# AdaLN feed-forward on eight cores: unit 0 of the weights loaded as fp32 over a hardware queue, its means ahead of the bias

## The chip, the cores and the metric

The kernel runs on the 8 cores of one Trainium2 chip. Each core computes 256 of the 2,048 rows and reads all the weights. The time of a run is the device time of the slowest core, in microseconds (us).

## What is computed

The reference, cut to what matters (the weights' straight-through term adds nothing to the value):

```python
def _L0_cond_ref(x, subjects, weights, bias):
    w = weights[subjects]
    b = bias[subjects]
    out = jnp.einsum('bct,bcd->bdt', x, w)
    out = out + b[:, :, None]
    return out
...
wb = w.astype(jnp.bfloat16)
wg = wb.reshape(-1, group_size)
scale = jnp.clip(jnp.mean(jnp.abs(wg), axis=-1, keepdims=True), 1e-08, None)
q = jnp.clip(jnp.round(wg / scale), -1.0, 1.0)
qs = (q * scale).reshape(w.shape).astype(w.dtype)
...
w1 = _ternary_weight(W_fc, GROUP)
h = jnp.einsum('bsd,hd->bsh', x, w1)
h = jnp.square(jax.nn.relu(h))
hn = _rms_norm(h)
w2 = _ternary_weight(W_proj, GROUP)
return jnp.einsum('bsh,dh->bsd', hn, w2)
...
x = x + _L0_ffn_ref(_L0_cond_ref(x, itok_B_0_7, L0_cond_weights, fside_8xS_0), L0_ffn_W_fc, L0_ffn_W_proj)
```

`x` is 32 x 64 x 512, a core has 4 of the 32 batches. The hidden width is 2,048, a group of weights 64.

## The kernel before

The 2,048 hidden columns are cut into 8 pairs of 256 columns (`NP`). Each pair has an `fc` unit and a `proj` unit of the weights, so there are 16 units (`NU`) of 128 x 1024 elements, 512 KB each in fp32. `unit_order` sets their order; unit 0 is the `fc` unit of pair 0.

**Transfers.** SP issues `small` (subject numbers and bias rows, L208) and `x` (L209). ScalarE issues `cond`, the condition weights of all subjects (L242). GpSimd issues the 16 units (L218): such a transfer converts fp32 to bf16 on its way into `w_raw`. Unit 0 is issued ahead of four small index constants, the others behind them.

**A unit's way.** VectorE clears the sign bits into `w_abs` (`absolute`, L309). TensorE multiplies by a block matrix, which gives every element the mean of its group (`means`, L450). ScalarE rounds that out of PSUM into `level` (`round_level`, L246). VectorE forms a code from weight and level (`code`, L315 and L318), ScalarE turns it into a digit of -1, 0 or 1 through a tanh (`digits`, L250), and VectorE multiplies digit and level into the fp32r weights (`final`, L324 or L327). All engines' programs are written out by hand; each waits on semaphores that the others count up. The means run three units ahead of the products (`AHEAD`).

**The front.** VectorE builds constants, then from `small` a one-hot matrix of the subjects, from it `bias_rhs` (8 x 256, the bias of the core's four batches; L382), and splits it into two fp32r parts `bias_hi` and `bias_lo` (L385, L387). Then it picks each batch's condition weights: a product with the one-hot matrix (L393), three halvings (L396, L399, L404), of which the last gives `cond_w`. Behind that stand `absolute(0)`, `code(0)`, `absolute(1)`, `y_low(0)`.

TensorE runs 13 products on zeros (L498), then the bias into both banks of `acc_ps` by four fp32r products with a matrix of ones (L503), then the means of unit 0, then y, the conditioned input, as 8 fp32 products of `x` and `cond_w` on top of the bias (L513), then the means of units 1 and 2. ScalarE takes the high part of y out of PSUM (`y_high`, L281), VectorE the low part (`y_low`, L346); both go into the first product.

**The loop** goes over the units: an `fc` unit is followed by the first product of its pair (L464), a `proj` unit by the second (L478). ScalarE computes relu, square and fourth power of each pair's hidden values (L257 to L276). Six of the eight fourth powers are added up by a DMA that accumulates (`h_sum<-h`, L235), issued by GpSimd behind the units; each waits until the one before has landed. VectorE adds the last one (`last_fourth_power`, L333).

**The end.** TensorE sums the squares (`sum_squares`, L492) ahead of the second product of pair 6. VectorE and GpSimd form the reciprocal root, and after the second product of the last pair VectorE scales and adds `x` (L438); SP stores the rows in two halves (L212).

TensorE's front, as it stands in the code:

```python
pe.wait_ge(bias_step, 6)
pe.wait_ge(dve_consts, 9)
for bank in range(2):
    for part in (bias_hi, bias_lo):
        nc.tensor.matmul(acc_ps[:, bank, :], ones8_r[:, :],
...
pe.wait_ge(spread_step, 3)
means(0)
pe.wait_ge(cond_w_ready, 2)
pe.wait_ge(x_in, 16)
```

Of the kernel before, what the change touches and what calls it, by code (L numbers as in the profile page):

```python
# [5 lines left out]
F32 = mybir.dt.float32  # L6
F32R = mybir.dt.float32r
# [4 lines left out]
ALU = mybir.AluOpType  # L12
# [4 lines left out]
P = 128  # L17
# [25 lines left out]
def build_adaln_ffn(nc, x, small, cond, w_units, out):  # L43
    ROWS, T = x.shape
# [18 lines left out]
    WARM_UP = 13  # L63
# [19 lines left out]
    with ExitStack() as ctx:  # L83
        def sb(name, shape, dt):
            return ctx.enter_context(nc.sbuf_tensor(name, shape, dt))

        def sem(name):
            return ctx.enter_context(nc.semaphore(name))


        w_raw = sb("w_raw", [P, NU, UNIT], BF16)
        w_abs = sb("w_abs", [P, A_BUFS, UNIT], BF16)
# [40 lines left out]
        bias_hi = sb("bias_hi", [N_SUBJ, B, C], F32R)  # L133
        bias_lo = sb("bias_lo", [N_SUBJ, B, C], F32R)
        ones8 = sb("ones8", [N_SUBJ, P], F32)
        ones8_r = sb("ones8_r", [N_SUBJ, P], F32R)
# [25 lines left out]

        abs_ready = sem("abs_ready")
# [42 lines left out]
        @block.sync  # L206
        def _(sp):
            sp.dma_start(small_sb[:, :], small).then_inc(small_in, 16)  # L208
            sp.dma_start(x_sb[:, :, :], x_tiles).then_inc(x_in, 16)  # L209
            for m in range(MT):  # L210
                sp.wait_ge(rows_ready, m + 1)
                sp.dma_start(out[m * P:(m + 1) * P, :], x_sb[:, m, :]).then_inc(stored, 16)  # L212
            sp.wait_ge(stored, 16 * MT)

        @block.gpsimd
        def _(pool):
            def load(u):
                pool.dma_start(w_raw[:, u, :], w_units[u]).then_inc(w_in[u], 16)  # L218

            load(0)  # L220
# [6 lines left out]
            for u in range(1, NU):  # L227
                load(u)
# [12 lines left out]
        def _(act):  # L241
            act.dma_start(cond_all[:, :, :], cond).then_inc(cond_in, 16)  # L242
# [40 lines left out]

            round_level(0)
# [19 lines left out]
        def _(dve):  # L304
            def absolute(u):
                dve.wait_ge(w_in[u], 16)
                if u >= A_BUFS:
                    dve.wait_ge(mean_mm, u - A_BUFS + 1)
                nc.vector.tensor_scalar(w_abs[:, u % A_BUFS, :].bitcast(I16), w_raw[:, u, :].bitcast(I16), 0x7FFF, None,  # L309
                                        ALU.bitwise_and).then_inc(abs_ready, 1)  # L310
# [43 lines left out]
            for q in range(4):  # L354
# [7 lines left out]
            dve.wait_ge(dve_consts, 7)  # L362
            nc.vector.tensor_copy(ones8_r[:, :], ones8[:, :]).then_inc(dve_consts, 1)
# [20 lines left out]
            dve.wait_ge(bias_step, 4)  # L384
            nc.vector.tensor_copy(bias_hi[:, :, :], bias_rhs[:, :, :]).then_inc(bias_step, 1)  # L385
            dve.wait_ge(bias_step, 5)
            nc.vector.tensor_tensor(bias_lo[:, :, :], bias_rhs[:, :, :], bias_hi[:, :, :].bitcast(F32),  # L387
                                    ALU.subtract).then_inc(bias_step, 1)
# [8 lines left out]
                                    ALU.add).then_inc(cond_step, 1)  # L397
            dve.wait_ge(cond_step, 3)
# [7 lines left out]
            absolute(0)  # L406
# [35 lines left out]
        def _(pe):  # L442
# [43 lines left out]
            def sum_squares():  # L486
                pe.wait_ge(dve_consts, 8)
# [11 lines left out]
            pe.wait_ge(bias_step, 6)  # L499
            pe.wait_ge(dve_consts, 9)  # L500
            for bank in range(2):
                for part in (bias_hi, bias_lo):
                    nc.tensor.matmul(acc_ps[:, bank, :], ones8_r[:, :],  # L503
                                     part[:, :, :].rearrange("n b c -> n (b c)").unsqueeze(1).to_broadcast(
                                         [N_SUBJ, 2, ROWS]), start=(part is bias_hi), stop=False)
            pe.wait_ge(spread_step, 3)
            means(0)
            pe.wait_ge(cond_w_ready, 2)
# [80 lines left out]
```

## Time and profile before

| | |
|---|---|
| median of 2 runs | 69.49 us (69.48 to 69.5) |
| the profiled execution | 68.38 us |
| its longest span (core 5) | 66.6 us |
| its shortest span (core 7) | 63.5 us |
| busy on core 5: PE, DVE, ACT, POOL | 77%, 79%, 63%, 23% |
| queue of GpSimd's transfers (q0) | 55.8% of 16 engines' span |
| HBM read and written | 9.21 MB, 0.52 MB |

A span goes from a core's first instruction to its last; the time of the execution has about 1.8 us more. PE is TensorE (PEld its weight loads), DVE VectorE, ACT ScalarE, POOL GpSimd, SP SyncE; a q behind the name is the engine's sequencer, where transfers are issued. The granted clock is the share of 2.4 GHz that TensorE was given: 1.00 is 2.4 GHz, 0.50 is 1.2 GHz. All times in a timeline are microseconds from the start of the core's span. In a row, the part in square brackets is the idle time of the engine ahead of it, and what ended it. The profile records an fp32 product as two instructions.

### The profile page before, as it was taken

What the parts mean: (1) busy time and instruction counts of PE and PEld (TensorE: products, weight loads), DVE (VectorE), ACT (ScalarE), POOL (GpSimd) and SP (SyncE); (2) the same over time, 40 slices, a digit from 0 to 9 for tenths busy, and PEclk for the clock granted to TensorE, in tenths of its full rate; (3) what the DMA queues carried; (4) which work ended last, traced back from release to release, by engine and by line L of the source; (5) the groups of instructions that cost most, each with busy time, mean ns of one, the idle gap of its engine ahead of it and who ended that gap; (6) DMA issues with size and microseconds to landing.
All of it is one profiled execution on the core that took longest, in us unless ns stands there. A gap on an engine that the chain in (4) does not pass through costs nothing.

```text
span 66.6 us, 874 instructions; the slowest of 8 cores (63.5 to 66.6 us)
## 1 busy us (share of the span) xinstructions
PE 51.3 (77%) x281; PEld 39.6 (59%) x281; DVE 52.8 (79%) x105; ACT 42.2 (63%) x67; POOL 15.5 (23%) x32
## 2 busy tenths in 40 slices
PE   2997239990999979394997999799799880999800
PEld 1343039960998956193866878569597540977500
DVE  4659947499999988899999999999999934940350
ACT  2400002874979999999998997999999991000000
POOL 3999994000000005000005050310400500040000
PEclk9999997579999999999999999999999999955996
DMA  0799999999998999999501709063270071000034
GB/s 0 179 292 153 132 165 123 187 159 167 164 156 146 164 187 193 142 180 180 102 17 34 123 0 157 0 109 53 38 129 0 0 133 25 0 0 0 0 138 177
DMA packets 4020, 7.16 MB, mean 108 GB/s; under 512 B 560, under 2 KB 560, under 8 KB 4016
## 3 DMA queue, kind: packets, MB, share of 16 engines
q0 software_dynamic: 3168, 5.77, 55.8%
q1 hardware_dynamic: 704, 1.08, 5.2%
q10 hardware_dynamic: 144, 0.26, 1.3%
q8 instruction: 2, 0.03, 0.2%
q14 instruction: 2, 0.02, 0.1%
HBM read 9.21 MB, written 0.52 MB: 146 GB/s over the span
## 4 chain that ended last, share of the span: by engine, by line
DMA 23%; issue 20%; DVE 17%; ACT 17%; PE 15%; POOL 1%; POOLq 1%; DVEq 1%
DMA h_sum<-h 18%; PE z_ps L464 6%; DMA small_sb<-small 5%; PE mean_ps L450 4%; ACT z_relu L257 3%; ACT h_hi L270 3%; PE acc_ps L513 3%; ACT h L264 3%; ACT w_raw L250 3%; PE acc_ps L478 3%; DVE w_abs L309 2%; DVE w_raw L318 2%; DVE y_lo L346 2%; DVE cond_pick L393 2%; DVE w1t L324 2%
## 5 line engine op out<-in xcount | busy, mean ns | idle before, releaser
L250 ACT ACTIVATE w_raw<-w_raw 128x1024 int16<-128x1024 bf16 x16 | 16.8, 1056 | 1.6 <-DVE w_raw L318 1.6
L464 PE MATMUL z_ps<-y_hi,w1t 128*128 128x256 f32 x64 | 16.9, 301 | 0.0
L464 PE MATMUL z_ps<-y_lo,w1t 128*128 128x256 f32 x64 | 15.6, 282 | 0.0
L478 PE MATMUL acc_ps<-w2t,h_hi 128*128 128x512 f32 x32 | 14.4, 449 | 0.3 <-DVE w2t L324 0.3
L235 POOL DMA_DIRECT2D h_sum<-h x6 | 5.3, 884 | 37.3 <-DMA h_sum<-h 19.8
L478 PE MATMUL acc_ps<-w2t,h_lo 128*128 128x512 f32 x32 | 13.6, 424 | 0.0
L464 PEld LDWEIGHTS z_ps<-y_hi,w1t 128*128 128x128 f32 x64 | 12.1, 189 | 0.7
L246 ACT CAST level<-mean_ps 128x256 bf16<-128x256 f32 (+1 forms) x16 | 7.5, 467 | 7.7 <-PE mean_ps L450 7.5
L464 PEld LDWEIGHTS z_ps<-y_lo,w1t 128*128 128x128 f32 x64 | 12.0, 188 | 0.2
L318 DVE TENSOR_TENSOR w_raw<-w_raw,level 128x1024 uint16<-128x1024 uint16 x16 | 11.1, 693 | 0.6
L324 DVE TENSOR_TENSOR w1t<-w_raw,level 128x1024 fp32r<-128x1024 int16 x8 | 9.8, 1221 | 0.0
L218 POOL DMA_DIRECT2D w_raw<-w_units x16 | 8.7, 552 | 0.8 <-POOLq L570 0.8
L450 PE MATMUL mean_ps<-w_abs,spread_fc 128*128 128x256 bf16 x32 | 4.9, 285 | 4.1 <-DVE w_abs L309 4.1
L478 PEld LDWEIGHTS acc_ps<-w2t,h_hi 128*128 128x128 f32 x32 | 6.6, 207 | 2.3 <-issue 0.7
L450 PE MATMUL mean_ps<-w_abs,spread_proj 128*128 128x512 bf16 x16 | 4.8, 384 | 3.8 <-DVE w_abs L309 3.8
L478 PEld LDWEIGHTS acc_ps<-w2t,h_lo 128*128 128x128 f32 x32 | 6.6, 206 | 1.4
L324 DVE TENSOR_TENSOR w2t<-w_raw,level 128x1024 fp32r<-128x1024 int16 x6 | 7.3, 1220 | 0.0
L309 DVE TENSOR_SCALAR w_abs<-w_raw 128x1024 int16<-128x1024 int16 x16 | 6.7, 421 | 0.0
L450 PEld LDWEIGHTS mean_ps<-w_abs,spread_fc 128*128 128x128 bf16 x32 | 2.9, 105 | 5.9 <-DVE w_abs L309 2.7
L340 DVE TENSOR_TENSOR h_lo<-h,h_hi 128x512 fp32r<-128x512 f32 x8 | 5.5, 687 | 0.3 <-ACT h_hi L270 0.3
L264 ACT ACTIVATE h<-z_relu 128x512 f32<-128x512 f32 x8 | 5.1, 632 | 0.3
L315 DVE TENSOR_SCALAR level<-level 128x256 bf16<-128x256 bf16 (+1 forms) x16 | 4.1, 254 | 1.4 <-ACT level L246 1.4
(53 smaller groups left out, 50.9 us busy)
## 6 DMA issues: line engine op xcount, KB each, us to landing
w_raw<-w_units POOLq DMA_DIRECT2D x16, 256.0 KB, 15.0
h_sum<-h POOLq DMA_DIRECT2D x6, 256.0 KB, 3.3
x_sb<-x SPq DMA_DIRECT2D x1, 512.0 KB, 4.8
out<-x_sb SPq DMA_DIRECT2D x2, 256.0 KB, 2.1
cond_all<-cond ACTq DMA_DIRECT2D x1, 256.0 KB, 3.5
small_sb<-small SPq DMA_DIRECT2D x1, 35.0 KB, 3.3
```

Of the source, the lines that this page charges most:

```text
L218: pool.dma_start(w_raw[:, u, :], w_units[u]).then_inc(w_in[u], 16)
L235: pool.dma_start(flat(h4_sum, 0), flat(h4, k), accum_op=ALU.add).then_inc(h4_added, 16)
L246: nc.scalar.copy(level[:, u, 0:width(u)], mean_cols(u)).then_inc(level_rounded, 1)
L250: nc.scalar.activation(w_raw[:, u, :].bitcast(I16), w_raw[:, u, :], ACT.Tanh, scale=-CODE).then_inc(digit_ready, 1)
L264: nc.scalar.activation(flat(h, k), flat(z_relu, k), ACT.Square).then_inc(h_ready, 1)
L309: nc.vector.tensor_scalar(w_abs[:, u % A_BUFS, :].bitcast(I16), w_raw[:, u, :].bitcast(I16), 0x7FFF, None, ALU.bitwise_and).then_inc(abs_r ...
L318: nc.vector.tensor_tensor(w, w, shared_level(u).bitcast(I16), ALU.subtract).then_inc(code_ready, 1)
L324: nc.vector.tensor_tensor(weights_of(u), digit, shared_level(u), ALU.mult).then_inc(w_final, 1)
L340: nc.vector.tensor_tensor(flat(h_lo, k), flat(h, k), flat(h_hi, k).bitcast(F32), ALU.subtract).then_inc(h_lo_ready, 1)
L450: mm = nc.tensor.matmul(mean_cols(u), spread[:, :], w_abs[:, u % A_BUFS, t * width(u):(t + 1) * width(u)], start=(t == 0), stop=(t == n - 1))
L464: mm = nc.tensor.matmul(z_ps[:, k % 2, j, :], w1t[:, k, t, j * P:(j + 1) * P], part[:, t, :], start=(t == 0 and part is y_hi), stop=(t == ...
L478: mm = nc.tensor.matmul(acc_ps[:, m, :], part[:, k % HILO_BUFS, j, rows], w2t[:, k, j, :], start=(k == 0 and j == 0 and part is h_hi), sto ...
```

## The change

Unit 0 is loaded without conversion as fp32 into a new tile `w_first`, by SP, as its first transfer; ScalarE rounds it to bf16 into `w_raw` as its first computation, counted by the new semaphore `first_rounded`, on which `absolute(0)` waits. `x` stays SP's second transfer. `small` is issued by ScalarE, ahead of `cond`. GpSimd issues unit 1 where unit 0 was, and the rest behind the constants.

The bias is multiplied as fp32: two products of `ones8` and `bias_rhs` replace four, and the split into `bias_hi` and `bias_lo` and the conversion of the ones go. On TensorE the means of unit 0 stand ahead of the bias. On VectorE `absolute(0)` stands between the second and the third step of the condition weights. There are 14 warm-up products in place of 13.

```diff
-    WARM_UP = 13
+    WARM_UP = 14
...
+        w_first = sb("w_first", [P, UNIT], F32)
...
         @block.sync
         def _(sp):
-            sp.dma_start(small_sb[:, :], small).then_inc(small_in, 16)
+            sp.dma_start(w_first[:, :], w_units[0]).then_inc(w_in[0], 16)
             sp.dma_start(x_sb[:, :, :], x_tiles).then_inc(x_in, 16)
...
-            load(0)
+            load(1)
...
-            for u in range(1, NU):
+            for u in range(2, NU):
                 load(u)
...
         @block.scalar
         def _(act):
+            act.dma_start(small_sb[:, :], small).then_inc(small_in, 16)
             act.dma_start(cond_all[:, :, :], cond).then_inc(cond_in, 16)
...
+            act.wait_ge(w_in[0], 16)
+            nc.scalar.copy(w_raw[:, 0, :], w_first[:, :]).then_inc(first_rounded, 1)
             round_level(0)
...
             def absolute(u):
-                dve.wait_ge(w_in[u], 16)
+                if u == 0:
+                    dve.wait_ge(first_rounded, 1)
+                else:
+                    dve.wait_ge(w_in[u], 16)
...
-            dve.wait_ge(dve_consts, 7)
-            nc.vector.tensor_copy(ones8_r[:, :], ones8[:, :]).then_inc(dve_consts, 1)
...
-            dve.wait_ge(bias_step, 4)
-            nc.vector.tensor_copy(bias_hi[:, :, :], bias_rhs[:, :, :]).then_inc(bias_step, 1)
-            dve.wait_ge(bias_step, 5)
-            nc.vector.tensor_tensor(bias_lo[:, :, :], bias_rhs[:, :, :], bias_hi[:, :, :].bitcast(F32),
-                                    ALU.subtract).then_inc(bias_step, 1)
...
+            absolute(0)
             dve.wait_ge(cond_step, 3)
...
-            absolute(0)
             code(0)
...
-            pe.wait_ge(bias_step, 6)
-            pe.wait_ge(dve_consts, 9)
-            for bank in range(2):
-                for part in (bias_hi, bias_lo):
-                    nc.tensor.matmul(acc_ps[:, bank, :], ones8_r[:, :],
-                                     part[:, :, :].rearrange("n b c -> n (b c)").unsqueeze(1).to_broadcast(
-                                         [N_SUBJ, 2, ROWS]), start=(part is bias_hi), stop=False)
+            pe.wait_ge(dve_consts, 8)
             pe.wait_ge(spread_step, 3)
             means(0)
+            pe.wait_ge(bias_step, 4)
+            for bank in range(2):
+                nc.tensor.matmul(acc_ps[:, bank, :], ones8[:, :],
+                                 bias_rhs[:, :, :].rearrange("n b c -> n (b c)").unsqueeze(1).to_broadcast(
+                                     [N_SUBJ, 2, ROWS]), start=True, stop=False)
```

The start of TensorE's program before, from the warm-up to the means of units 1 and 2 (`mean_ps` holds the means, `acc_ps` bias and y):

```order
L498 MATMUL z_ps<-warm 128x512 x13
L503 MATMUL acc_ps<-bias_hi,ones_r 128x512
L503 MATMUL acc_ps<-bias_lo,ones_r 128x512
L503 MATMUL acc_ps<-bias_hi,ones_r 128x512
L503 MATMUL acc_ps<-bias_lo,ones_r 128x512
L450 MATMUL mean_ps<-w_abs,spread_fc 128x256 x4
L513 MATMUL acc_ps<-cond_w,x_sb 128x128 x8
L450 MATMUL mean_ps<-w_abs,spread_fc 128x256 x8
```

The same place of TensorE's program in the changed kernel:

```order
L496 MATMUL z_ps<-warm 128x512 x14
L449 MATMUL mean_ps<-w_abs,spread_fc 128x256 x4
L502 MATMUL acc_ps<-bias_rhs,ones 128x512 x2
L510 MATMUL acc_ps<-cond_w,x_sb 128x128 x8
L449 MATMUL mean_ps<-w_abs,spread_fc 128x256 x8
```

The bias stood ahead of the means of unit 0; it now stands between them and y.

VectorE before, from the bias to the first `y_lo` (`cond_pick` holds the condition weights that are picked):

```order
L382 TENSOR_TENSOR bias_rhs<-onehot,small_sb 8x256
L385 CAST bias_hi<-bias_rhs 8x256
L387 TENSOR_TENSOR bias_lo<-bias_rhs,bias_hi 8x256
L393 TENSOR_TENSOR cond_pick<-cond_all,onehot 128x1024
L396 TENSOR_TENSOR cond_pick<-cond_pick 128x2x256
L399 TENSOR_TENSOR cond_pick<-cond_pick 128x2x128
L404 TENSOR_TENSOR cond_w<-cond_pick 64x2x64 x2
L309 TENSOR_SCALAR w_abs<-w_raw 128x1024
L315 TENSOR_SCALAR level<-level 128x256
L318 TENSOR_TENSOR w_raw<-w_raw,level 128x1024
L309 TENSOR_SCALAR w_abs<-w_raw 128x1024
L346 TENSOR_TENSOR y_lo<-acc_ps,y_hi 128x512
```

VectorE at the same place in the changed kernel:

```order
L386 TENSOR_TENSOR bias_rhs<-onehot,small_sb 8x256
L392 TENSOR_TENSOR cond_pick<-cond_all,onehot 128x1024
L395 TENSOR_TENSOR cond_pick<-cond_pick 128x2x256
L315 TENSOR_SCALAR w_abs<-w_raw 128x1024
L399 TENSOR_TENSOR cond_pick<-cond_pick 128x2x128
L404 TENSOR_TENSOR cond_w<-cond_pick 64x2x64 x2
L321 TENSOR_SCALAR level<-level 128x256
L324 TENSOR_TENSOR w_raw<-w_raw,level 128x1024
L315 TENSOR_SCALAR w_abs<-w_raw 128x1024
L352 TENSOR_TENSOR y_lo<-acc_ps,y_hi 128x512
```

The two parts of the bias are gone, and the first `w_abs` has moved up two places, ahead of `cond_w`.

## Rows read from the trace of the kernel before

**Rows 1.** Spans of the cores: length and mean granted clock
```profile
core 2: 66.0 us, clock 0.948
...
core 5: 66.6 us, clock 0.939
```

**Rows 2.** The page, core 5: TensorE clock and DMA rate in 40 slices of 1.66 us
```profile
PEclk9999997579999999999999999999999999955996
...
GB/s 0 179 292 153 132 165 123 187 159 167 164 156 146 164 187 193 142 180 180 102 17 34 123 0 157 0 109 53 38 129 0 0 133 25 0 0 0 0 138 177
```

**Rows 3.** Timeline, core 5, front: start, length (us), engine, line, operation [idle before]
```profile
0.74 0.40 ACTq L242 DMA_DIRECT2D cond_all<-cond  x1
...
1.18 0.42 SPq L209 DMA_DIRECT2D x_sb<-x  x1
...
4.92 0.43 DVE L385 CAST bias_hi<-bias_rhs 8x256 fp32r<-8x256 f32 x1
...
5.73 1.20 DVE L393 TENSOR_TENSOR cond_pick<-cond_all,onehot 128x1024 f32<-128x1024 f32 x1
...
6.19 0.39 PE L503 MATMUL acc_ps<-bias_lo,ones_r 8*128 8x512 f32 x1
...
6.42 0.39 PE L503 MATMUL acc_ps<-bias_hi,ones_r 8*128 8x512 f32 x1
...
7.69 0.42 DVE L399 TENSOR_TENSOR cond_pick<-cond_pick 128x256 f32<-128x256 f32 x1
...
8.78 0.43 DVE L309 TENSOR_SCALAR w_abs<-w_raw 128x1024 int16<-128x1024 int16 x1
...
9.79 4.00 PE L513 MATMUL acc_ps<-cond_w,x_sb 128*128 128x128 f32 x16
...
12.44 1.06 ACT L250 ACTIVATE w_raw<-w_raw 128x1024 int16<-128x1024 bf16 x1
```

**Rows 4.** Timeline, core 2, front
```profile
11.39 0.43 DVE L309 TENSOR_SCALAR w_abs<-w_raw 128x1024 int16<-128x1024 int16 x1 [2.80 <-DMA w_raw<-w_units]
...
12.77 3.81 PE L513 MATMUL acc_ps<-cond_w,x_sb 128*128 128x128 f32 x16
...
15.48 0.69 DVE L346 TENSOR_TENSOR y_lo<-acc_ps,y_hi 128x512 fp32r<-128x512 f32 x1 [0.77 <-ACT y_hi L281]
```

**Rows 5.** Timeline, core 2, end
```profile
52.69 0.87 POOL L235 DMA_DIRECT2D h_sum<-h  x1 [3.06 <-DMA h_sum<-h]
...
56.75 0.69 DVE L333 TENSOR_TENSOR h_sum<-h_sum,h 128x512 f32<-128x512 f32 x1
...
62.09 1.41 DVE L438 SCALAR_TENSOR_TENSOR x_sb<-acc_ps,rinv,x_sb 128x512 f32<-128x512 f32 x2 [2.18 <-issue]
```

**Rows 6.** Timeline, core 5, end
```profile
52.37 0.87 POOL L235 DMA_DIRECT2D h_sum<-h  x1 [4.97 <-DMA h_sum<-h]
...
55.79 0.69 DVE L333 TENSOR_TENSOR h_sum<-h_sum,h 128x512 f32<-128x512 f32 x1 [1.88 <-DMA h_sum<-h]
...
56.63 1.02 PE L492 MATMUL mean_ps<-ones_col,h_sum 128*128 128x1 f32 x8 [2.00 <-DVE h_sum L333]
...
62.69 1.41 DVE L438 SCALAR_TENSOR_TENSOR x_sb<-acc_ps,rinv,x_sb 128x512 f32<-128x512 f32 x2 [3.72 <-issue]
```

**Rows 7.** DMA issues, core 5: KB, median us to landing
```profile
x_sb<-x SPq DMA_DIRECT2D x1, 512.0 KB, 4.8
...
cond_all<-cond ACTq DMA_DIRECT2D x1, 256.0 KB, 3.5
```

**Rows 8.** DMA issues, core 2, first 40 us
```profile
x_sb<-x SPq DMA_DIRECT2D x1, 512.0 KB, 6.5
```

**Rows 9.** The y product (L513), core 7, by stretch: busy us (records), granted clock, DMA
```profile
core 7: us, PE busy (x) PEld busy (x), PEclk, DMA share, GB/s
10.00:11.00 1.00, 1.00 (x6) 1.00 (x6) 0.50 0.88 115
...
12.30:13.30 1.00, 1.00 (x6) 1.00 (x5) 1.00 1.23 195
```

More of the change, by code:

```diff
@@ L132, in build_adaln_ffn @@
         bias_rhs = sb("bias_rhs", [N_SUBJ, B, C], F32)
-        bias_hi = sb("bias_hi", [N_SUBJ, B, C], F32R)
-        bias_lo = sb("bias_lo", [N_SUBJ, B, C], F32R)
         ones8 = sb("ones8", [N_SUBJ, P], F32)
-        ones8_r = sb("ones8_r", [N_SUBJ, P], F32R)
         mean_ps = ctx.enter_context(nc.psum_tensor("mean_ps", [P, MEAN_BANKS, BANK], F32))
@@ L161, in build_adaln_ffn @@
         y_lo_ready = sem("y_lo_ready")
+        first_rounded = sem("first_rounded")
         abs_ready = sem("abs_ready")
@@ L486, in sum_squares @@
             def sum_squares():
-                pe.wait_ge(dve_consts, 8)
                 pe.wait_ge(level_rounded, NU - MEAN_BANKS + NU % MEAN_BANKS + 1)
```

## Prediction, on record before the changed kernel ran

> **What bounds the kernel now.** I read the spans of all cores first, since the slowest core is the metric. Core 5 takes 66.6 us and core 2 66.0 us [rows 1]; these two are read side by side below, as they end late for different reasons. The profiled execution took 68.38 us, 1.8 us beyond its longest span, and 1.1 us less than the median of the runs shown, 69.49 us. I work out a difference of spans and take it off that median.
>
> The page's slices show the DMA rate and the granted TensorE clock [rows 2]. The transfers run from the second slice to the twentieth without a pause (some 33 us), and the clock of core 5 falls twice, around slices 7 to 9 and in slices 36 and 37, near the end.
>
> The timelines of the front come next. On core 5, VectorE works without a gap from `bias_hi` to the first `w_abs` at 8.78 us; the y product, behind the means of unit 0, starts at 9.79 [rows 3]. On core 2 the same `w_abs` starts at 11.39, after an idle 2.80 us that the load of unit 0 ended; its y product starts at 12.77 [rows 4]. So the late cores wait for unit 0's transfer, and the early one for VectorE's chain.
>
> From the y product on, core 2 is bound by VectorE: `y_lo` starts 2.71 us after it (15.48 against 12.77) [rows 4], and the addition of the last fourth power at 56.75 finds no wait in front of it [rows 5]. Addition minus y start is 44.0 us, and from the addition to the end of the span it is 9.2 us (66.0 - 56.75) [rows 1, 5]. A core that nothing else holds therefore ends 53.2 us after its y start.
>
> Core 5 is different. Its y product began 3 us earlier than core 2's, yet its addition starts at 55.79, after 1.88 us of waiting for `h_sum`, the DMA that accumulates the fourth powers; TensorE sat idle 2.00 us, and VectorE then waited 3.72 us for the last products, where core 2 waited 2.18 [rows 5, 6]. The difference, 1.54 us, is the second fall of the clock [rows 2]. Two limits lie beside each other, then: VectorE's work since y, and the queue of `h_sum` transfers that GpSimd issues behind the weights. GpSimd issues each only when the one before it has landed. On core 5 the last left at 52.37 and let the addition go at 55.79, 3.42 us later [rows 6]; on core 2 it left at 52.69, so the addition could start no sooner than 56.1 [rows 5]. It starts at 56.75: core 2 has 0.65 us to win before the second limit holds it.
>
> **VectorE's chain.** Two conversions go: `cond_pick` can start where `bias_hi` stood, 4.92 instead of 5.73, so -0.81 us [rows 3]. The conversion of the ones goes as well, and counts nothing, as VectorE waited for `small` afterwards. The first `w_abs` moves between two additions of `cond_pick` and costs 0.43 + 0.03 us there. `cond_w` ends at 8.75 now and would end at 8.75 - 0.81 + 0.46 = 8.40. `w_abs` itself would run from 6.88 (7.69 - 0.81) to 7.3 if its data is there.
>
> **Unit 0's load.** It becomes the first transfer of SP's queue, where `x` was second. `x`, of the same 512 KB, took 4.8 us from an issue at 1.18 on core 5 and 6.5 us on core 2 [rows 3, 7, 8]; issued at 0.75, where `small` was,, unit 0 lands at 5.6 to 7.3 us. ScalarE then rounds it. No row shows that form: VectorE passes over as many elements in 0.43 us (`w_abs`) and 1.20 us (`cond_pick`), which are my bounds, and I take ScalarE's own activation of 128x1024 elements, 1.06 us [rows 3]. Rounded at 6.7 to 8.4, the `w_abs` ends at 7.3 (core 5's chain decides) to 8.8 (the load decides), and `cond_w` at 8.4 to 9.9. Behind ScalarE's new wait stand only the level of unit 0, which needs it anyway. Behind the new wait of VectorE stand the last `cond_pick` addition and `cond_w`, and for them TensorE waits: that is the price on a core where the load is late, up to 1.5 us, still less than the wait that goes.
>
> `small` now leaves through ScalarE's queue at the same time as before, and `cond` behind it, 0.4 us later (one issue). It landed 3.5 us after its issue at 0.74 [rows 3, 7]; 4.7 us is before the 4.92 at which it is wanted, so 0, and up to 0.5 us with more traffic beside it. `x` goes behind 512 KB more. At the some 190 GB/s of the early slices [rows 2] this adds 2.7 us: landing at 8.3 on core 5 (1.18 + 4.8 = 6.0 before), 10.0 to 10.4 on core 2, each about 1 us ahead of its use below. At most it would add a whole flight, 4.8 to 6.5 us, and then `x` would be the last to come on every core.
>
> **TensorE.** The fourteenth warm-up product costs 0.2 us in a stretch where it waits anyway. Four fp32r products of the bias go, 0.23 us apart (6.19 to 6.42), and two fp32 ones come. The trace records an fp32 product twice: y is 8 in the program's order and 16 in the trace. So four records of 512 columns come. Below they cost what the four old ones did, 0.92 us. Above: y's 16 records of 128 columns take 3.81 us on core 2, 0.24 us each [rows 4], and as many fall into a microsecond at the granted clock 0.50 as at 1.00 [rows 9]; scaled by columns that is 0.96 each, 3.8 us together. But at half clock, 1.2 GHz, 0.24 us are 288 periods, at most 2.25 for a column; 512 columns take at most 1152 periods, 0.48 us at full clock. I take 1.9 us at full and 3.8 us at half clock. The Trainium skill, FP8 and Floating Point Precision, section TensorE Precision Notes, says that a true fp32 product makes four passes through the array; by it the two products are eight passes of 512 columns, and with the 0.23 us of a pass that row shows, 1.84 us. The trace's doubled record agrees as far as it goes.
>
> What is new is the place: the means of unit 0 stand ahead of the bias and the bias ahead of y, so the bias, which lay in a wait before, is now on the path. From the end of `w_abs` to the product behind the means it is 0.58 us on core 5 (9.21 to 9.79 [rows 3]) and 0.95 on core 2, whose clock was low (11.82 to 12.77 [rows 4]). Core 5: 7.3 + 0.6 + 1.9 = 9.8 (9.79 before): gain 0. Core 2: 8.8 + 0.6 + 1.9 = 11.3 (12.77 before): gain 1.4 us. At half clock, 0.95 + 3.8, y would start at 12.1 to 13.6.
>
> **What is left behind y.** The code of unit 0 comes earlier, and saves nothing: ScalarE turns it into digits only behind `y_high`, as before. From the same order follow the same 53.2 us. The GpSimd queue holds 15 units in place of 16, but as much is read in all. Unit 0's 256 KB at the 165 GB/s or so of the later slices [rows 2] are 1.6 us; if SP's transfer needs as much of the same 16 engines, the stream ends when it did. The Trainium skill, DMA: Bandwidth & Descriptors, section Issuing engines are not separate DMA queues, says that DMAs of different issuers run on the same 16 engines and interleave. By it moving the load gives no bandwidth, and the stream's end stays at the 33 us of the slices. I take 0.3 us earlier, from bounds of 0 and 1.6.
>
> **The sum.** Core 2 (span 66.0): y gives 1.4, of which the accumulation lets 0.65 through, and 0.3 as its queue is free earlier: 65.05 us. Core 5 (66.6): y gives 0, the queue 0.3: 66.3; if its clock holds at the end, 64.8. The slowest of eight lies between, and I take 65.8, 0.8 us less than 66.6: 69.49 - 0.8 = 68.7 us.
>
> **Rivals.**
> - *Both limits give way.* The stream on GpSimd's queue ends up to 1.6 us earlier, so the accumulations do too, and no clock falls at the end. For it: `x` on SP's queue came in without the 2.80 us that unit 0 kept core 2 waiting. Slowest 64.6, -2.0: 67.5 us. Chance 0.25.
> - *Nothing reaches the end.* Core 5 is held by accumulation and clock, neither of which the edit touches; or the bias falls into a half-clock stretch, and y starts at 12.1 to 13.6 against 12.77. Against: every late core loses its wait for unit 0. Slowest 66.6: 69.5 us. Chance 0.18.
> - *Slower: the gain turns into idle time of TensorE ahead of the sum of squares.* Where VectorE arrives earlier and the accumulation does not, TensorE waits as on core 5, 2.00 us, and the clock falls for the last products. On core 2 this costs 1.54: 56.1 + 9.2 + 1.54 = 66.9, +0.3: 69.8 us. It decides once such a core's VectorE is 2 us ahead of 56.1, a y start under 10.1 (54.1 - 44.0). On core 5 one accumulation also landed late: GpSimd waited 4.97 us for it, on core 2 3.06 [rows 5, 6]. The 1.9 us more on such a core would give 68.8, 71.7 us. Chance 0.12.
>
> **How the numbers follow.** Forecast 0.45 at 68.7, the rivals 0.25, 0.18 and 0.12. A measurement of this kernel tells about 2%, 1.4 us, from no change: 68.1 and 70.9. Faster by over 2%: nearly all of the first rival and a tenth of the forecast, 0.28. Slower: under half of the third, 0.05. Same: 0.67. The range 67.3 to 69.9 takes in the first two rivals and the nearer end of the third; the forecast's own is 68.1 to 69.2.
>
> **What would show it.** In the changed profile: `w_abs` of unit 0 at 6.9 to 8.4 on all cores, after no DMA wait, at most one for ScalarE; four bias records of 0.5 us between means and y; y at 9.8 to 11.3, the early cores unmoved; more cores whose last addition waits for `h_sum`. Wrong would be y over 12 on the late cores (bias at half clock, or `x` late), or first accumulations landing over 1 us earlier than before, with no wait at the last addition.

## The result, and the profile after

The changed kernel took 74.2 us (median of 11 runs, 73.82 to 75.33), the kernel before 69.3 us beside it (10 runs, 67.74 to 69.93): a ratio of 1.091, with a 95% interval of 1.083 to 1.100. It is slower: each of its runs lies above each of the kernel before. Some executions of every kernel are slower, with the cores of a die at a lower clock; the medians take in all executions and the ratios the fast ones alone, so a ratio (here 9%) can differ from the quotient of the medians (7%). The forecast was 68.7 us, with a chance of 0.05 for slower.

The profiled execution took 74.51 us. The spans of its cores, which went up to 66.6 us before [rows 1], with the mean granted clock:

```profile
core 0: 68.7 us, clock 0.916
core 1: 72.4 us, clock 0.905
core 2: 72.4 us, clock 0.903
core 3: 68.7 us, clock 0.901
core 4: 72.6 us, clock 0.883
core 5: 68.4 us, clock 0.925
core 6: 71.7 us, clock 0.904
core 7: 68.9 us, clock 0.918
```

Every core is later (the spans before went from 63.5 to 66.6), so this is no matter of one straggler. The front of core 4 in its timeline, to be laid beside [rows 3, 4]; L286 is the rounding of unit 0, L376 the first reader of `small`, L392 the first of `cond`, L502 the bias, L510 y:

```profile
6.82 1.04 ACT L286 CAST w_raw<-w_first 128x1024 bf16<-128x1024 f32 x1 [3.88 <-DMA w_first<-w_units]
7.00 0.16 DVE L376 CAST itok_f<-small_sb 8x4 f32<-8x4 int32 x1 [3.72 <-DMA small_sb<-small]
...
12.19 1.23 DVE L392 TENSOR_TENSOR cond_pick<-cond_all,onehot 128x1024 f32<-128x1024 f32 x1 [4.33 <-DMA cond_all<-cond]
13.45 0.69 DVE L395 TENSOR_TENSOR cond_pick<-cond_pick 128x512 f32<-128x512 f32 x1
14.06 0.42 DVE L315 TENSOR_SCALAR w_abs<-w_raw 128x1024 int16<-128x1024 int16 x1
...
14.62 1.01 PE L449 MATMUL mean_ps<-w_abs,spread_fc 128*128 128x256 bf16 x4 [8.32 <-DVE w_abs L315]
...
15.56 3.78 PE L502 MATMUL acc_ps<-bias_rhs,ones 8*128 8x512 f32 x4
...
19.27 4.10 PE L510 MATMUL acc_ps<-cond_w,x_sb 128*128 128x128 f32 x16
...
22.16 0.69 DVE L352 TENSOR_TENSOR y_lo<-acc_ps,y_hi 128x512 fp32r<-128x512 f32 x1 [4.80 <-ACT y_hi L281]
```

Two things stand out. Unit 0 is in at 6.82 and rounded at 7.86, and nobody takes it up before 14.06: VectorE waits first for `small`, then 4.33 us for `cond`, and the first `w_abs` is written behind that. And the bias takes 3.7 us of TensorE between the means and y, at a granted clock of 0.50 (the window from 15.60 to 19.30 us). The chain of waits of the same core, in order of time (start, length, what), puts these two first:

```profile
1.17 10.92 DMA cond_all<-cond
12.19 1.24 DVE cond_pick L392
...
14.62 1.01 PE mean_ps L449 x4
15.63 3.71 PE acc_ps L502 x4
19.34 2.18 PE acc_ps L510 x8
```

The page shows the clock and the transfers (issue to landing):

```profile
PEclk9999855555555599999999999999999999999999
...
w_first<-w_units SPq DMA_DIRECT2D x1, 512.0 KB, 6.1
x_sb<-x SPq DMA_DIRECT2D x1, 512.0 KB, 12.1
...
cond_all<-cond ACTq DMA_DIRECT2D x1, 256.0 KB, 10.9
small_sb<-small ACTq DMA_DIRECT2D x1, 35.0 KB, 6.2
```

`small`, 35 KB, takes as long as unit 0's 512 KB: 6.2 and 6.1 us. `cond`, which took 3.5 us before [rows 7], takes 10.9. A slice is 1.8 us, so the half clock lasts from about 9 to 25 us: means, bias and y all fall into it.

Read the same way from the timelines of all eight cores, in the order of the cores:

| us | before | after |
|---|---|---|
| `cond_pick` starts | 5.3 to 5.7 | 8.2, 10.4, 10.6, 8.2, 12.2, 7.9, 9.6, 8.4 |
| first `w_abs` starts | 9.7, 10.5, 11.4, 10.6, 9.1, 8.8, 10.9, 8.4 | 10.1, 12.2, 12.5, 10.1, 14.1, 9.8, 11.5, 10.3 |
| y starts | 10.7, 11.8, 12.8, 11.9, 10.5, 9.8, 12.3, 9.8 | 15.3, 17.5, 17.7, 15.3, 19.3, 15.0, 16.7, 15.5 |

From `cond_pick` to y it is 7.1 us on every core of after. The median start of y goes from 11.2 to 16.1 us, 4.8 later before rounding, and the median time from 69.3 to 74.2, 4.9 more. Of the 4.8, 0.8 is the later `w_abs` (10.1 to 10.9 in the median), and 4.0 the longer way from it to y (5.2 us in place of 1.0 to 1.4), of which the bias is 3.7. The slowest core tells the same: core 4 starts y 6.5 us later than core 2 did before (19.3 against 12.8), and its span is 6.6 us longer (72.6 against 66.0 [rows 1]).

The end of the kernel adds nothing of its own. Core 4, near the last addition:

```profile
59.11 0.87 POOL L234 DMA_DIRECT2D h_sum<-h  x1 [4.32 <-ACT h L276]
...
63.42 0.69 DVE L339 TENSOR_TENSOR h_sum<-h_sum,h 128x512 f32<-128x512 f32 x1
```

GpSimd now waits for ScalarE's fourth power, and no longer for the accumulation before it as in [rows 5, 6], and the addition finds no wait; so it is on all eight cores. From the addition to the end of core 4's span it is 9.2 us, as on core 2 before.

### The profile page after: what moved, and what is told of

It reads as the page before. It is cut to its first block, busy times and chain, and to the rows that moved or that the text cites. A ratio compares the mean times of both kernels' runs of the same rounds, so it can differ in the third digit from the quotient of the medians.

```text
span 72.6 us, 870 instructions; the slowest of 8 cores (68.4 to 72.6 us)
## 1 busy us (share of the span) xinstructions
PE 53.9 (74%) x279; PEld 39.5 (54%) x282; DVE 51.7 (71%) x102; ACT 43.2 (59%) x68; POOL 15.1 (21%) x31
## 4 chain that ended last, share of the span: by engine, by line
PE 20%; DMA 20%; issue 19%; DVE 18%; ACT 15%; POOL 1%; POOLq 1%; DVEq 1%; ACTq 1%
DMA cond_all<-cond 15%; PE z_ps L463 5%; PE acc_ps L502 5%; DMA h_sum<-h 5%; PE mean_ps L449 4%; DVE w_abs L315 3%; ACT z_relu L257 3%; ACT h_hi L270 3%; PE acc_ps L510 3%; ACT h L264 3%; ACT w_raw L250 3%; DVE w1t L330 3%; PE acc_ps L477 3%; DVE w_raw L324 2%; DVE y_lo L352 2%
## 5 line engine op out<-in xcount | busy, mean ns | idle before, releaser
L477 PE MATMUL acc_ps<-w2t,h_hi 128*128 128x512 f32 x32 | 13.5, 420 | 0.3 <-DVE w2t L330 0.3
L449 PE MATMUL mean_ps<-w_abs,spread_fc 128*128 128x256 bf16 x32 | 6.0, 327 | 10.1 <-DVE w_abs L315 10.1
L477 PE MATMUL acc_ps<-w2t,h_lo 128*128 128x512 f32 x32 | 12.6, 395 | 0.0
L463 PEld LDWEIGHTS z_ps<-y_hi,w1t 128*128 128x128 f32 x64 | 12.1, 189 | 0.7
L463 PEld LDWEIGHTS z_ps<-y_lo,w1t 128*128 128x128 f32 x64 | 12.1, 188 | 0.2
L449 PEld LDWEIGHTS mean_ps<-w_abs,spread_fc 128*128 128x128 bf16 x32 | 3.2, 114 | 12.3 <-issue 8.8
L217 POOL DMA_DIRECT2D w_raw<-w_units x15 | 8.2, 553 | 0.8 <-POOLq L567 0.8
L477 PEld LDWEIGHTS acc_ps<-w2t,h_hi 128*128 128x128 f32 x32 | 6.0, 189 | 2.1 <-issue 0.7
L449 PE MATMUL mean_ps<-w_abs,spread_proj 128*128 128x512 bf16 x13 | 4.2, 383 | 3.6 <-DVE w_abs L315 3.4
L477 PEld LDWEIGHTS acc_ps<-w2t,h_lo 128*128 128x128 f32 x32 | 6.0, 189 | 1.2
L496 PE MATMUL z_ps<-warm 128*128 128x512 bf16 x14 | 5.1, 545 | 1.2 <-DVE warm L356 1.2
## 6 DMA issues: line engine op xcount, KB each, us to landing
x_sb<-x SPq DMA_DIRECT2D x1, 512.0 KB, 12.1
cond_all<-cond ACTq DMA_DIRECT2D x1, 256.0 KB, 10.9
```

Of the source, the lines that this page charges most:

```text
L449: mm = nc.tensor.matmul(mean_cols(u), spread[:, :], w_abs[:, u % A_BUFS, t * width(u):(t + 1) * width(u)], start=(t == 0), stop=(t == n - 1))
L463: mm = nc.tensor.matmul(z_ps[:, k % 2, j, :], w1t[:, k, t, j * P:(j + 1) * P], part[:, t, :], start=(t == 0 and part is y_hi), stop=(t == ...
L477: mm = nc.tensor.matmul(acc_ps[:, m, :], part[:, k % HILO_BUFS, j, rows], w2t[:, k, j, :], start=(k == 0 and j == 0 and part is h_hi), sto ...
```

## The experiments

Twelve kernels ran, each timed beside the kernel before. Theory Q: `cond` is late since it stands behind `small` in ScalarE's queue, and `small` goes packet by packet against unit 0 (a packet, as the profile counts them, is in the main one row of a transfer). Theory B: the fp32 bias between means and y costs its whole length. Three questions are asked: what each costs alone, why `small` is slow, and whether the parts add.

### What each part costs

**`small` back on SP, ahead of unit 0** (the changed kernel otherwise):

```diff
+            sp.dma_start(small_sb[:, :], small).then_inc(small_in, 16)
             sp.dma_start(w_first[:, :], w_units[0]).then_inc(w_in[0], 16)
...
-            act.dma_start(small_sb[:, :], small).then_inc(small_in, 16)
```

> The changed kernel with one line moved: small is issued by SP again, as its first transfer ahead of w_first, so that cond is alone in ScalarE's queue. Theory Q: cond was late (landing 7.8 to 12.1 us in the changed profile) because it stood in one queue behind small, whose 128 packets of 280 bytes took turns with w_first's packets of 4 KB. Then cond lands at 4.2 to 5.5 us again, cond_pick starts at about 5, and y is held by unit 0's rounding or by the bias: y start 12 to 14 instead of 15 to 19.3, time 69.5 to 71. Rival R: cond is late because 512 KB more share the same engines ahead of it. Then cond still lands at 7 us or later, and the time stays above 73.

Measured: 69.5 us (68.78 to 70.0), before beside it 69.11. `cond` landed at 3.7 to 4.9 us, as theory Q had it and against rival R; `cond_pick` starts at 4.3 to 5.3 us on all cores, but y only at 12.8 to 13.5. Core 4 in its timeline:

```profile
4.29 1.21 DVE L392 TENSOR_TENSOR cond_pick<-cond_all,onehot 128x1024 f32<-128x1024 f32 x1
...
7.50 0.43 DVE L315 TENSOR_SCALAR w_abs<-w_raw 128x1024 int16<-128x1024 int16 x1 [1.27 <-ACT w_raw L286]
...
8.60 1.98 PE L502 MATMUL acc_ps<-bias_rhs,ones 8*128 8x512 f32 x4
...
12.87 3.37 PE L510 MATMUL acc_ps<-cond_w,x_sb 128*128 128x128 f32 x13 [2.29 <-DMA x_sb<-x]
```

This is the front that the change was to give: no wait for `cond`, `w_abs` at 7.50, the bias in 1.98 us. Yet y waits another 2.29 us for `x`. `x` lands at 12.3 to 13.3 us on all cores; in the changed kernel it came at 8.7 to 9.4 on the four early ones. Two things hold y here. On five cores it waits for `x`. On cores 0, 1 and 3 it doesn't: there the bias took 3.8 us, at a granted clock of 0.50 again, with TensorE idle for only 2.0 to 2.3 us ahead of the means, and y follows it without a wait. So one edit takes 4.7 us off the changed kernel, and `x` or the bias keeps the rest.

**The bias ahead of the means of unit 0** (the changed kernel otherwise):

```diff
-            pe.wait_ge(spread_step, 3)
-            means(0)
             pe.wait_ge(bias_step, 4)
             for bank in range(2):
...
+            pe.wait_ge(spread_step, 3)
+            means(0)
```

> The changed kernel with the two fp32 bias products ahead of the means of unit 0, the rest as it is. Theory B: the bias between means and y costs its whole 3.7 us of half clock, and ahead of the means it lies in TensorE's wait for cond: y starts 3.7 us earlier, time 74.2 - 3.7 = 70.5. Rival: the products only move the wait, because y then waits for cond_w or x: the gain is under 1.5 us, above 72.7.

Measured: 70.13 us (69.94 to 70.53), 4.1 less than the changed kernel. `cond` is as late as there (`cond_pick` at 8.0 to 10.4), but y starts at 11.3 to 13.7. Core 5:

```profile
6.51 1.98 PE L500 MATMUL acc_ps<-bias_rhs,ones 8*128 8x512 f32 x4
7.99 1.23 DVE L392 TENSOR_TENSOR cond_pick<-cond_all,onehot 128x1024 f32<-128x1024 f32 x1 [2.06 <-DMA cond_all<-cond]
...
9.86 0.42 DVE L315 TENSOR_SCALAR w_abs<-w_raw 128x1024 int16<-128x1024 int16 x1
...
11.30 2.00 PE L510 MATMUL acc_ps<-cond_w,x_sb 128*128 128x128 f32 x7
```

The bias lies inside the wait for `cond`: y starts 1.4 us after `w_abs` on all eight cores, in place of 5.2. The forecast by theory B, 70.5 us, was met.

**The bias edit alone, on the kernel before**, behind the means and ahead of them. The loads stay as they were:

```diff
-                for part in (bias_hi, bias_lo):
-                    nc.tensor.matmul(acc_ps[:, bank, :], ones8_r[:, :],
...
+            pe.wait_ge(spread_step, 3)
+            means(0)
+            pe.wait_ge(bias_step, 4)
+            for bank in range(2):
+                nc.tensor.matmul(acc_ps[:, bank, :], ones8[:, :],
```

> The kernel before with the bias part of the change alone: fp32 products, no split on VectorE, means of unit 0 ahead of the bias; all transfers as before. Theory B (the place costs the whole product): cond_w is ready 0.8 us earlier, but y waits for the first w_abs (8.4 to 11.4 us, the load of unit 0 by GpSimd), then means 0.4 to 0.9, then the bias, 1.95 us at full and 3.8 at half clock: y start up by 2 to 3.8 us, time 69.1 + 2.5 = 71.6 (70.5 to 72.9). Rival: the bias costs only where cond is late; with the transfers of before the time stays within 0.7 us of 69.1.

> The same without the new place: the two fp32 products stand ahead of the means of unit 0, as the four fp32r ones did. They take 1.95 us instead of 0.92, inside TensorE's wait, and cond_w is ready 0.8 us earlier. Theory: unit 0 still holds all cores but the earliest, so y starts as before, 9 to 12.8, and the time is 68.5 to 69.4. If it lands at 71 or more, the fp32 product itself and not its place is what costs.

Measured: 72.21 us behind the means (ratio 1.048, 1.014 to 1.082), 69.02 ahead of them (1.012, 0.979 to 1.045), before 68.79. Core 7 of the first, and of the second:

```profile
8.34 0.44 DVE L306 TENSOR_SCALAR w_abs<-w_raw 128x1024 int16<-128x1024 int16 x1 [1.29 <-DMA w_raw<-w_units]
...
9.51 3.77 PE L493 MATMUL acc_ps<-bias_rhs,ones 8*128 8x512 f32 x4
...
13.22 1.07 PE L501 MATMUL acc_ps<-cond_w,x_sb 128*128 128x128 f32 x3
```

```profile
6.80 1.98 PE L491 MATMUL acc_ps<-bias_rhs,ones 8*128 8x512 f32 x4
...
9.47 0.43 DVE L306 TENSOR_SCALAR w_abs<-w_raw 128x1024 int16<-128x1024 int16 x1 [1.76 <-DMA w_raw<-w_units]
...
10.83 2.52 PE L501 MATMUL acc_ps<-cond_w,x_sb 128*128 128x128 f32 x10
```

Both forecasts were met, and theory B holds: the place alone makes 3.2 us (72.21 against 69.02, with no overlap between the runs). Where the fp32 form fills a wait, no cost stands clear of the noise, though the interval, up to 1.045, doesn't exclude a small one.

**The clock.** 34 warm-up products in place of 14 in the changed kernel:

```diff
-    WARM_UP = 14
+    WARM_UP = 34
```

> The changed kernel with 34 warm-up products in place of 14 (20 more at 0.21 to 0.43 us, to about 10 us). If the bias costs 3.78 us instead of 1.95 only because TensorE idled at half clock while cond was late, means and bias shrink by 0.5 and 1.8 us and the time falls by about 2 on the cores where the warm-up ends before the first w_abs: 72. If it stays at 74, the clock is not worth anything there, or falls again in the rest of the wait (the late cores wait to 14 us).

Measured: 72.03 us (71.17 to 73.46), 2.2 less than the changed kernel; against the kernel before beside it (68.79) it is 3.2 more, where the changed kernel has 4.9. Core 0, whose window from 11.60 to 13.40 us, the bias, has a granted clock of 1.00 (in the changed kernel it is 0.50 in core 4's bias, 15.60 to 19.30):

```profile
8.59 1.23 DVE L392 TENSOR_TENSOR cond_pick<-cond_all,onehot 128x1024 f32<-128x1024 f32 x1 [2.12 <-DMA cond_all<-cond]
...
11.55 1.98 PE L502 MATMUL acc_ps<-bias_rhs,ones 8*128 8x512 f32 x4
```

The bias takes 1.98 us on six cores, 2.37 on core 1 and 2.11 on core 7. So of its 3.78 us in the changed kernel 1.8 is the half clock, and 0.4 more comes from the means (1.01 against 0.60). From `w_abs` to y it is 3.0 us on those six cores in place of 5.2. These 2.2 us agree with the medians; by the kernels before, beside which the two ran, the gain is 1.7.

### Why `small` is slow

**Only `small` moved to ScalarE's queue, on the kernel before**:

```diff
-            sp.dma_start(small_sb[:, :], small).then_inc(small_in, 16)
...
+            act.dma_start(small_sb[:, :], small).then_inc(small_in, 16)
             act.dma_start(cond_all[:, :, :], cond).then_inc(cond_in, 16)
```

> The kernel before with one line moved: small is issued by ScalarE ahead of cond, SP issues x alone; no w_first, no more bytes than before. Theory Q: x's 2 KB packets now compete with small's, and cond waits behind them: cond lands 1 to 3 us later, at 5.5 to 7, but VectorE waits for unit 0 until 8.4 to 11.4 us anyway, so the early cores lose 1 to 2 us and the late ones little: 69.3 to 70.8. Rival R: no bytes are added, so cond lands at 4.7 (one issue later) and the time stays at 69.3.

Measured: 69.58 us, before beside it 69.11. Not a byte more is moved, and `cond_pick` starts at 5.8 to 9.2 us in place of 5.3 to 5.7. `cond` lands at 5.5 to 9.1, on four cores later than the 5.5 to 7 of theory Q, and against rival R, which had 4.7. The time moves by less than its noise: `cond_pick` starts 1.3 us later in the median, but the first `w_abs` only 0.3 (10.3 against 10.1), as it had waited for unit 0 before. As rival R forecast the same time, only the landing of `cond` tells the two apart.

**`cond` ahead of `small`** in the changed kernel, as it is and with the bias ahead of the means:

```diff
-            act.dma_start(small_sb[:, :], small).then_inc(small_in, 16)
             act.dma_start(cond_all[:, :, :], cond).then_inc(cond_in, 16)
+            act.dma_start(small_sb[:, :], small).then_inc(small_in, 16)
```

> The kernel after, with the two loads of ScalarE's queue swapped: cond first, small behind it. Theory Q (small's 128 short packets take turns with the 4096-byte packets of the other queues, and cond stands behind them): cond lands at 4.5 to 6, small still late, at 6 to 9, so that the subject masks, about 0.9 us of VectorE work, are ready at 7 to 9.5, and cond_pick starts there: y at 14 to 16.5, 72 to 73.5 us, a gain of 1 to 2. Rival (cond is late because w_first and x take the engines' bytes, whatever the order in its own queue): cond lands at 8 to 12 as in the kernel after, and 74 to 75 us.

> The same with the bias ahead of means(0) on TensorE. If the two parts add as long as x is in: 3.7 us less than the run with cond ahead of small alone, 68.5 to 70 us. If x or the bias's own wait for small is the last: y waits for x, and 70 to 71 us.

Measured: 74.19 us (ratio 1.079, 1.065 to 1.094) and 72.56 us (1.049, 1.031 to 1.066). In the first `cond` came at 5.3 to 7.7 us, in place of 7.8 to 12.1, so its place in its own queue had held it, against the rival. But `small` came at 8.2 to 11.0, later than the 6 to 9 that I had expected, and as the one-hot matrix is made from it, `cond_pick` started at 9.0 to 11.8. Core 4 of the first:

```profile
9.44 0.16 DVE L376 CAST itok_f<-small_sb 8x4 f32<-8x4 int32 x1 [6.16 <-DMA small_sb<-small]
...
10.23 1.20 DVE L392 TENSOR_TENSOR cond_pick<-cond_all,onehot 128x1024 f32<-128x1024 f32 x1
```

Both forecasts of the time missed (72 to 73.5, and 68.5 to 71); the first came to the rival's 74, for another reason than the rival's. 35 KB behind `cond` cost as much as `cond` behind 35 KB. In the second the bias is fed from `small` as well, so it starts at 9.8 to 11.9 and is still on the path.

**Unit 0 in two halves**, of 2,048 bytes for each partition in place of 4,096:

```diff
-            sp.dma_start(w_first[:, :], w_units[0]).then_inc(w_in[0], 16)
+            for part in range(2):
+                cols = slice(part * UNIT // 2, (part + 1) * UNIT // 2)
+                sp.dma_start(w_first[:, cols], w_units[0][:, cols]).then_inc(w_in[0], 16)
...
-            act.wait_ge(w_in[0], 16)
+            act.wait_ge(w_in[0], 32)
```

> The kernel after, with unit 0 loaded in two column halves of 128 packets of 2048 bytes each, in place of 128 of 4096: the same bytes, one more issue of 0.4 us on SP. Theory Q, turns by packet: in the kernel after small lands 0.2 us behind unit 0 on every core whose landing was read, so its 128 packets went one for one with unit 0's 128. With twice as many packets in unit 0, small should be through when half of them are: at 3.5 to 5.5 us in place of 4.9 to 8.2, and cond, next in that queue, 1 to 2.5 us earlier than 7.8 to 12.1: y at 13 to 17.5 and 72.5 to 74 us. Rival (small's short packets are slow by themselves, whatever stands beside them): small again at 5 to 8, beside or behind unit 0, cond as in the kernel after, and 74.2 us or 0.4 more by the issue ahead of x.

Measured: 71.33 us (71.18 to 72.6), before beside it 68.28: a ratio of 1.062 (1.058 to 1.067). That is 2.9 us less than the changed kernel, more than either theory gave; but the kernel before ran a microsecond faster beside it as well. Over the kernel before beside it the loss is 3.1 us in place of 4.9; theory Q's 72.5 to 74 us lie 3.2 to 4.7 over the 69.3. The queues between 3 and 4 us (packets, MB, share of the 16 engines); q1 carries SP's transfers, q10 ScalarE's. Core 0 of the changed kernel, and of this one:

```profile
q1 hardware_dynamic: 105, 0.33, 82.2%
q10 hardware_dynamic: 103, 0.03, 11.9%
```

```profile
q1 hardware_dynamic: 142, 0.26, 68.4%
q10 hardware_dynamic: 108, 0.07, 28.1%
```

In the changed kernel the two queues move the same number of packets in this microsecond, 105 and 103, but 0.33 MB against 0.03. `small` is 128 rows of 280 bytes, unit 0 is 128 rows of 4,096, and `small` landed 0.2 us after unit 0 on each of the eight cores (4.9 after 4.7, 8.2 after 8.0). The same holds wherever two transfers of 128 rows lead the two queues, whatever their rows: `small` and `cond` (rows of 2,048 bytes) landed 0.2 to 0.4 us apart on all cores of the kernel before, `cond` and unit 0 0.1 to 0.2 apart on all cores of the run with `cond` first. And `small` is not slow by itself: at the head of SP's queue it took 2.9 to 3.3 us from its issue in the kernel before. The Trainium skill, DMA: Bandwidth & Descriptors, section Queues, rings and completion order, says that each DMA engine goes round-robin between the queues that it has work for, at the granularity of a packet; the equal counts agree.

The run with unit 0 in halves bears this out in part only. With 256 packets in unit 0, `small` landed 1.0 to 2.0 us ahead of it. Most of that is unit 0, which came at 5.6 to 8.9 us in place of 4.7 to 8.0, some 1.3 later in the median; `small`, at 4.3 to 7.7, gained 0.3 in the median. Theory Q forecast 3.5 to 5.5, and the rival's 5 to 8 fits the late cores as well. The counts between 3 and 4 us, 142 and 108, aren't equal either, and neither are those of the changed kernel's core 0 a microsecond later, 112 and 53. `cond` gained what theory Q forecast: 5.8 to 9.1 us in place of 7.8 to 12.1, 1.4 us earlier in the median; the rival had it unmoved. As the edit also issues `x` 0.5 us later, that gain isn't the packets' alone for certain. So it is shown that `cond` was late by its place behind `small`; that `small` was late by its number of packets is what the counts and the paired landings say, without the size coming out right.

### Whether the parts add

**Both undone: `small` on SP, and the bias ahead of the means** (the two edits above):

> Both edits: small on SP's queue ahead of w_first, and the bias ahead of the means. If theories Q and B hold together, y starts when cond_w and the first w_abs are ready, 8.5 to 10 us, and nothing is left of the loss; the accumulating transfers then bind the end as the prediction said: 66.5 to 69. If R holds for the load, y starts at 11.5 to 15 and the time is 70 to 72.

Measured: 70.01 us (69.71 to 70.55), before 69.11. The expectation missed. The numbers are those of rival R, its mechanism isn't: `cond` landed at 3.8 to 4.7 and `cond_w` was ready at 9.1 to 9.9 us, but `x` came at 12.1 to 14.8, and y, which now waits for it on all eight cores, started at 12.2 to 15.0. Each edit alone wins over 4 us, both together no more than one.

**Unit 0 behind `cond`**, with `small` and `x` on SP and the bias first:

```diff
-            sp.dma_start(w_first[:, :], w_units[0]).then_inc(w_in[0], 16)
+            sp.dma_start(small_sb[:, :], small).then_inc(small_in, 16)
             sp.dma_start(x_sb[:, :, :], x_tiles).then_inc(x_in, 16)
...
-            act.dma_start(small_sb[:, :], small).then_inc(small_in, 16)
             act.dma_start(cond_all[:, :, :], cond).then_inc(cond_in, 16)
+            act.dma_start(w_first[:, :], w_units[0]).then_inc(w_in[0], 16)
```

> The changed kernel with bias ahead of means and the four first transfers in another order: SP issues small and x, ScalarE cond and w_first behind it. Theory Q (each engine takes packets of its queues in turn, and a queue's order decides who waits): small and cond land at 3.6 to 4.3 as before, x at 6 to 8, w_first last at 7.5 to 10; y starts 0.8 us behind the first w_abs, at 10 to 12, time 68 to 69.5. Rival R (the bytes ahead decide): the same bytes come in by the same time, so one of x and w_first lands at 12 or later, as x did with w_first ahead of it, and the time is 70.

Measured: 68.86 us, before 68.79: a ratio of 0.997 (0.984 to 1.010), and theory Q's time was met. Unit 0 came at 9.1 to 9.6 us. `x` landed later, at 9.8 to 10.6 (the expectation had 6 to 8), but the way from unit 0 over rounding, `w_abs` and means is longer, and it decides: y starts at 11.7 to 12.2 on every core. Core 5:

```profile
9.63 1.04 ACT L286 CAST w_raw<-w_first 128x1024 bf16<-128x1024 f32 x1 [6.68 <-DMA w_first<-w_units]
10.71 0.43 DVE L315 TENSOR_SCALAR w_abs<-w_raw 128x1024 int16<-128x1024 int16 x1 [4.20 <-ACT w_raw L286]
```

Four transfers feed y and the first code (`small`, `cond`, `x`, unit 0), and in each order tried one of them holds y up.

**Half of y ahead of the means**, a candidate built on the kernel before with the bias first: the wait for unit 0 is filled with y.

```diff
             for t in range(KT):
+                if t == 2:
+                    pe.wait_ge(spread_step, 3)
+                    means(0)
...
-            round_level(0)
             y_high(0)
+            round_level(0)
```

> A candidate for a faster version: the kernel before with the fp32 bias ahead of means(0), the first half of y (bank 0) ahead of means(0) too, and y_high(0) ahead of round_level(0) on ScalarE. TensorE stands idle until unit 0 has come (w_abs(0) starts at 8.4 to 11.4 us), while cond_w is ready at about 7: the first half of y, about 2 us, moves into that wait. If y is on the path (as the constant of 53.2 us from y's start to the end says), y's second half starts right behind means(0) and the end comes 1 to 2 us earlier: 67.0 to 68.3 us against 69 before. Rival: the end follows w_abs(0) and the codes, not y; then no change, 68.5 to 69.5.

Measured: 69.13 us, before 69.19: a ratio of 0.997 (0.983 to 1.011). The rival held. y starts at 7.4 to 8.8 us, 1.2 to 4.5 us earlier than before, and the spans are 65.1 to 66.4. The chain of core 0 now begins:

```profile
1.26 9.49 DMA w_raw<-w_units
10.78 0.44 DVE w_abs L306
11.35 1.03 PE mean_ps L440 x4
12.40 0.38 ACT level L243
13.06 0.69 DVE w_raw L315
14.09 0.60 DVE y_lo L343
```

It leads through unit 0's code, and y is no longer in it at its start. No kernel that ran beat the one before by more than the noise.

## Why the prediction was wrong

**`cond`: the step that failed.** "`small` now leaves through ScalarE's queue at the same time as before, and `cond` behind it, 0.4 us later (one issue) ... 4.7 us is before the 4.92 at which it is wanted, so 0, and up to 0.5 us with more traffic beside it." `cond` landed at 7.8 to 12.1, 3 to 7 us late. I had counted `small` by its issue alone. It landed with unit 0, at 4.9 to 8.2 us, and `cond`, behind it in the queue, 2.2 to 5.2 us later. The experiments with `small` on SP (`cond` at 3.7 to 4.9) and with `cond` first (5.3 to 7.7) show that the place behind `small` did it; that `small` went by its 128 packets, one for one with unit 0's, is the likely reason. The rivals had no term for it either.

**`w_abs`.** The forecast put its start at 6.9 to 8.4 us; it came at 9.8 to 14.1. That the data would be there was right: unit 0 landed at 4.7 to 8.0 (forecast 5.6 to 7.3), the rounding took 1.04 (forecast 1.06), and VectorE waited for neither. But `w_abs` stands behind `cond_pick` in VectorE's order, so the load of unit 0 was hidden behind another wait. On core 2 it was to come 3.0 us earlier (8.4 against 11.39) and came 1.1 later, at 12.5.

**The bias: right in size, wrong in level and in the place of the risk.** Taken at 1.9 us at full and 3.8 at half clock, measured 1.98 and 3.78; the 0.48 and 0.96 us a record that I worked out from y's records [rows 4, 9] came out at 0.50 and 0.94, so that the 0.48, called the most it could be, was a little short. But the sum took the full clock. In the changed kernel the bias took 3.77 to 3.78 us on every core, with TensorE idle for 3.1 to 8.3 us ahead of the means. I had the case as part of a rival (y at 12.1 to 13.6, no gain) and didn't ask whether the idle time ahead of it would itself be longer. It is 1.8 us of the miss. A clock that holds is not to be had from an early `cond` alone: with `small` on SP three cores still took 3.8 us.

**From y to the end: right on five cores.** The forecast was 53.2 us. After has 53.3 to 53.4 on five cores, the slowest among them; on cores 1, 2 and 6 it is 54.7 to 55.0. Core 1 in the window from 20 to 30 us (busy times of the engines, then clock, DMA share and GB/s), where core 0 is at 1.00:

```profile
20.00:30.00 10.00, 7.95 (x48) 7.16 (x48) 8.63 (x15) 6.59 (x11) 0.00 (x0) 0.78 1.07 176
```

The clock fell a second time there: on core 1 it is back at 1.00 between 22 and 24 us and at 0.50 from 25 to 27. And the constant holds only as long as y is the last to come. In the run with half of y first, y began 1.2 to 4.5 us earlier and the time did not move; whether an earlier y alone could have won core 2 its 1.4 us is therefore open.

**`x`.** Forecast at 8.3 to 10.4, measured 8.7 to 13.3; never waited for in the changed kernel. The 8.3 was a slip in the sum: its own terms, 6.0 and 2.7, give 8.7, and nothing hung on it. The bound "the last to come on every core" describes the run with both edits undone.

**The accumulation.** "More cores whose last addition waits for `h_sum`", and the 0.3 us of an earlier queue: neither shows. With VectorE 5 us later the accumulation has time. The same holds for the slower rival: the result has its sign, but not its mechanism, since TensorE's idle time came at the front and not ahead of the sum of squares.

**The sum.** y was forecast at 9.8 to 11.3 and came at 15.0 to 19.3. Against the middle of the forecast (10.6) the median is 5.5 us late: 3.2 by `w_abs` (10.9 against 7.7), 1.8 by the bias's clock, and 0.5 by the means at half clock and what lies around them. The time missed by as much (74.2 against 68.7).

**What stays open.** Why `x`, behind unit 0 on SP, lands 3 to 4 us later on the early cores once `small` is on SP too, was not taken apart. On core 0 between 5 and 8 us the transfers moved 0.59 MB in the changed kernel and 0.31 in the run with `small` on SP, where ScalarE's queue was done and GpSimd's had 0.16 of them beside SP's 0.15. Fewer bytes moved, then, and half of them for GpSimd; why, no run shows. The gains of moving `small` and of moving the bias don't add because `x` is then the last. Open is also by how much a packet delays the other queue, as the run in halves did not give theory Q's size.

## What to carry to other kernels

Where a short transfer stands ahead of a needed one in a queue, count its packets and those of the other queues beside it, and not its bytes alone: here the 35 KB did least harm at the head of the queue, ahead of the big loads and not beside them. Before a wait is taken away, list all the transfers that feed the next join, and ask which is last when each of the others is moved: here, with `small` and `cond` in by 5 us, `x` came only at 12 to 15. And work that lies in an engine's wait is free only there: what is put between the end of a wait and the next join costs its full length, at the clock that the wait has left.

## What the runs showed of the hardware

- 128 packets of 280 bytes landed 0.2 us after 128 of 4,096 bytes in the queue beside them, on all eight cores; on core 0, 103 and 105 packets of the two moved in the same microsecond.
- The fp32 product of 8x512, recorded twice: 0.50 us a record at a granted clock of 1.00 (1.98 for four), 0.94 at 0.50 (3.78).
- The half clock could be kept away with TensorE work that has no use: with 20 more products on zeros the bias took 1.98 us on six cores in place of 3.78, and the time was 72.03 us in place of 74.2.
- The same wait doesn't always bring the same clock: with TensorE idle for 2.0 to 2.9 us ahead of the means, three cores had the bias in 3.8 us and three in 1.98.
- With the rows of a 512 KB load halved, at the same bytes, its landings were 5.6 to 8.9 us in place of 4.7 to 8.0, and those of `cond`, second in the other queue, 5.8 to 9.1 in place of 7.8 to 12.1.
